# Mamba-2 mixer with int8 feed-forward on one core: the next chunk's token transposes, C.B product and B transpose moved ahead of this chunk's diagonal product

**Profile.** One profiled execution on the slowest core, in us unless ns is written; L12 is line 12 of the kernel. 1 busy time (PEld: TensorE's weight loads), 2 busy tenths in 40 slices (PEclk: granted clock), 3 DMA queues, 4 the chain that ended last, 5 costly groups with the idle time before them and its releaser, 6 DMA issues. The chain is left out here.

```text
span 2034.5 us, 30312 instructions
## 1 busy us (share of the span) xinstructions
PE 1929.3 (95%) x9704; PEld 1562.3 (77%) x9704; DVE 1530.5 (75%) x1847; ACT 1005.2 (49%) x2280; POOL 1148.2 (56%) x851
## 2 busy tenths in 40 slices
PE   6499999999999999999999999999999999998996
PEld 5378888888788878888788878887888788776885
DVE  7877787777687767778677757777776877796777
ACT  5355555454455545555545545554555555532431
POOL 3475647566555665665555645566557475742433
PEclk9799999999999999999999999999999999988998
DMA  2321212122122221221222112222112122201211
GB/s 102 110 100 69 86 67 83 63 76 78 46 74 71 73 83 67 79 72 68 67 78 76 60 55 73 81 73 79 67 68 81 63 92 67 89 21 42 73 46 42
DMA packets 55536, 145.63 MB, mean 72 GB/s; under 512 B 11841, under 2 KB 17089, under 8 KB 51266
## 3 DMA queue, kind: packets, MB, share of 16 engines
q1 hardware_dynamic: 55362, 143.46, 20.7%
HBM read 138.19 MB, written 5.25 MB: 71 GB/s over the span
## 5 line engine op out<-in xcount | busy, mean ns | idle before, releaser
L699 DVE SCALAR_TENSOR_TENSOR xch<-psum,cw,xch 128x1023 f32<-128x1023 f32 x180 | 229.7, 1276 | 240.1 <-ACT xch L522 240.0
L544 ACT ACTIVATE lm<-abc,tabs 128x128 f32<-128x128 f32 x1024 | 312.8, 388 | 42.1 <-POOL abc L422 37.3
L958 PE MATMUL psum<-xt_h,unit_wh 128*128 128x512 f32 x656 | 264.3, 403 | 39.9 <-issue 24.2
L476 POOL TENSOR_TENSOR xdt<-xtok,tabs 128x512 f32<-128x512 f32 x128 | 207.9, 1624 | 166.6 <-ACT xtok L549 166.6
L1096 PEld LDWEIGHTS psum<-xdt,lm 128*128 128x128 f32 x2048 | 249.8, 193 | 63.4 <-issue 52.3
L472 POOL TENSOR_TENSOR xdec<-xtok,tabs 128x512 f32<-128x512 f32 x112 | 149.5, 1335 | 248.5 <-ACT xtok L549 234.7
L958 PE MATMUL psum<-xt_l,unit_wh 128*128 128x512 f32 x656 | 261.5, 399 | 0.0
L958 PE MATMUL psum<-xt_h,unit_wl 128*128 128x512 f32 x656 | 260.9, 398 | 0.0
L1096 PE MATMUL psum<-xdt,lm 128*128 128x64 f32 x2048 | 244.7, 273 | 6.5 <-DVE lm L882 6.5
L882 DVE TENSOR_TENSOR lm<-lm,gb 128x1024 f32<-128x1024 f32 x128 | 187.5, 1465 | 62.0 <-ACT gb L551 41.7
L958 PE MATMUL psum<-gate_wh,xt_h 128*128 128x512 f32 x512 | 212.6, 415 | 0.7 <-ACT gb L551 0.7
(11 more groups left out here) (172 smaller groups left out, 4288.1 us busy)
## 6 DMA issues: line engine op xcount, KB each, us to landing
abc<-acs_scratch SPq DMA_DIRECT2D x128, 512.0 KB, 3.8
unit_raw<-w_unit SPq DMA_DIRECT2D x79, 256.0 KB, 2.6
raw<-w_out SPq DMA_DIRECT2D x16, 1026.0 KB, 5.0
raw<-w_gate SPq DMA_DIRECT2D x16, 1024.0 KB, 4.8
f_raw<-w_unit SPq DMA_DIRECT2D x20, 256.0 KB, 2.6
down_raw<-w_down SPq DMA_DIRECT2D x11, 256.0 KB, 2.8
acc<-x SPq DMA_DIRECT2D x2, 1024.0 KB, 6.5
tables_scratch<-xch SPq DMA_DIRECT2D x1, 2048.0 KB, 7.6
```

The lines of the kernel that those rows point to most:

```text
L476: pool.tensor_tensor(heads(xdt[:, :]), heads(xtok[:, :]), per_head(tb[:, 3, c, :]), ALU.mult).then_inc(sem["xdt"], 1)
L544: last = act.activation(lm[c % 2][:, h, :], abc[c % 2][:, h, :], ACT.Exp, bias=tabs[half][:, 0, c, h:h + 1])
L699: dve.scalar_tensor_tensor(dst[:, j:TOK], prod[:, 0:TOK - j], w[:, 3 - j:4 - j], dst[:, j:TOK], ALU.mult, ALU.add).then_inc(sem["tap"], 1)
L958: mm = pe.matmul(dst, a, b, start=(i == 0), stop=(i == n - 1))
```

**Starting point.**

| what | value |
|---|---|
| measured time, median of 3 | 2038.2 us (2036.19 to 2038.89) |
| span of the profiled execution | 2034.5 us |
| TensorE matmul busy over the span | 1929.3 us, 95% |
| VectorE / GpSimd / ScalarE busy | 75% / 56% / 49% |
| TensorE matmul busy from 200 to 1900 us | 1657.64 of 1700.00 us, granted clock 0.98 |
| idle of TensorE just before the diagonal product's matmuls, whole span | 6.5 us in all, ended by the masked decay matrix (L882) |
| idle of TensorE just before the unit projection's matmuls, whole span | 39.9 us in all, 24.2 us of it put down to issue |

**Computes.**

```python
proj = hidden_states @ in_proj_w.T            # gate, x/B/C, dt
hBC = silu(causal_conv4(x/B/C) + conv_b)
Gm = einsum('bclhn,bcshn->bclsh', Cch, Bch)    # C.B product of a chunk
M = Gm * exp(segment_sum(A_dt))                # decay matrix of each head
Y_diag = einsum('bclsh,bcshp->bclhp', M, xch)  # diagonal product
states = einsum('bclhn,bclhp->bchpn', B_decay, xch)
Y_off = einsum('bclhn,bchpn->bclhp', Cch, carried_states) * exp(A_cumsum)
y = Y_diag + Y_off + D * x
y = rmsnorm(y) * norm_w * silu(gate)
out = y @ out_proj_w.T
```

**Patch.** To_tokens ahead of the diagonal product.

The block that ends in `to_tokens`, with its three waits, is moved from behind the diagonal product to in front of the waits of the diagonal product. No instruction is added or removed, and no other engine's list changes.

```diff
                             pe.matmul(p_state, gb[:, 1, :], xdec[:, :], start=True, stop=True).then_inc(sem["states"], 1)
+                        if c < NCH - 1 or more:
+                            if c == NCH - 1:
+                                pe.wait_ge(sem["unit_done"], conv_no(unit_no(g, half, units(half, last))))
+                            if not start:
+                                pe.wait_ge(sem["zl"], n)
+                            pe.wait_ge(sem["gate_silu"], n + 1)
+                            to_tokens(n + 1, (c + 1) % NCH, (half + (c + 1) // NCH) % 2,
+                                      g + 1 if half == 1 and c == NCH - 1 else None)
                         pe.wait_ge(sem["mmat"], n + 1)
                         pe.wait_ge(sem["xdt"], n + 1)
                         if not start:
                             pe.wait_ge(sem["y"], n)
                         for h in range(HH):
                             hc = slice(h * HEAD_P, (h + 1) * HEAD_P)
                             mm = pe.matmul(p_ydiag[:, hc], lm[c % 2][:, h, :], xdt[:, hc], start=True, stop=True)
                         mm.then_inc(sem["ydiag"], 1)
-                        if c < NCH - 1 or more:
-                            if c == NCH - 1:
-                                pe.wait_ge(sem["unit_done"], conv_no(unit_no(g, half, units(half, last))))
-                            if not start:
-                                pe.wait_ge(sem["zl"], n)
-                            pe.wait_ge(sem["gate_silu"], n + 1)
-                            to_tokens(n + 1, (c + 1) % NCH, (half + (c + 1) // NCH) % 2,
-                                      g + 1 if half == 1 and c == NCH - 1 else None)
```

**Estimate beforehand.** TensorE was taken to bound the slots. Silu stalls of 8.1 us a half-group, times 16, gave 130 us; a copy added perhaps 8, vanishing waits and fewer units took about 10 back: +128 us, 2166 us, range 2142 to 2192.

**Effect.** Change in run time: +5.9%.

| | before | after |
|---|---|---|
| measured median | 2037.23 us (4 runs) | 2157.39 us (4 runs, 2154.35 to 2160.89) |
| ratio | | 1.0591, 95% interval 1.0576 to 1.0606 |
| span of the profiled execution | 2034.5 us | 2157.3 us |
| TensorE matmul busy | 1929.3 us, 95% | 1964.1 us, 91% |
| granted clock, mean | 0.975 | 0.974 |

What follows compares the result with a forecast made beforehand.

Steps and rivals of the forecast that it cites:

- TensorE bounds the slots, so a stall counts one for one: In the slots TensorE is busy 1657.64 of 1700 us, so an added stall lengthens the kernel almost one for one.
- The stall of each kind of slot: Ahead of the transposes, TensorE waits for gate_silu: 0.77 to 1.72 us a slot, 8.1 us a half-group, 130 us for 16.
- Fixed delays: Silu waits run from the end of the gate projection or the unit, so a later TensorE doesn't shrink them.
- The copy in chunk 7 of every second half-group: On VectorE a copy stands ahead of the silu step there, adding perhaps 8 us in all.
- The waits that vanish: Waits removed by the earlier C.B copy, with the last half-group's fewer units, take about 10 us back.
- smaller last half-group: The last half-group has fewer units; with the vanishing waits this takes about 10 us back.
- The sum: Whole kernel: 130 us of stalls, perhaps 8 us more, about 10 us back; net about +128 us, 2166 us.
- The chances: For the whole kernel: 0.02 faster, 0.01 within 0.2%, 0.97 slower.
- four pairs of rows that all pointed the same way: In chunks 2, 3, 7 and 0 the silu step ended 0.66, 0.57, 1.52 and 1.43 us after the diagonal product started.
- The strongest way to the other side: ScalarE and VectorE get tokens 1.7 us sooner, run ahead and hide the silu wait; TensorE's waits vanish; near 2030 us.

**Why the prediction was right, and where it was off.**

**The main cause.** The C.B product and the B transpose write the PSUM bank that holds the gate projection, so they must wait until VectorE's silu step has read the gate. In the old order TensorE did the 1.7 us diagonal product in that time. In the new one it stands still. The idle time of TensorE that ends with the silu step rose from 1.1 us to 101.2 us, and the kernel went from 2037.23 to 2157.39 us. A slot is one chunk of one half-group. The 16 slots of two half-groups make a group; six of the eight groups are iterations of a loop, and the first and the last are written out. With only that wait moved forward and all instructions in the old order, the kernel took 2127.0 us, and a loop iteration, from the end of its first silu step to that of its last, was 213.5 to 215.2 us, close to the changed kernel (mostly 214.6) and far from the old one (199.9). With only the x transposes moved, which write another bank than the gate and need no silu step, the kernel took 2035.2 us. With the whole block moved but waiting only for the tanh ahead of the silu step, it took 2068.6 us. In that kernel VectorE multiplied by the tanh in place of the gate.

The order has a small cost of its own. With the wait alone moved, a slot of chunk 1, 3, 4 or 6 grew by 0.7 us, with the whole change by 0.8 us. With the x transposes alone ahead, a loop iteration was 201.0 us, 1.1 us above the old one; shorter pauses where the loop jumps back hid that in the total.

The Trainium skill says in "PSUM — Partial Sum Buffer", section "PSUM bank collisions raise a hardware error", that PSUM has to be guarded by bank and partition quadrant, not by address. By that rule the wait would stay if the two results were put in other columns of the gate's bank. In this kernel they lie in the gate's own first 256 columns, so the address alone asks for the wait too. Every kernel here keeps the guard, and none gave the two results a bank of their own, so no run shows what happens without it. What the runs show is the price of waiting at this place, the 101.2 us.

**TensorE bounds the slots, so a stall counts one for one.** Right. It was busy 1657.64 of 1700 us between 200 and 1900 us; after the change it is busy 1587.31 us in the same window. In the kernel before, the silu steps of the slots run from 109 to 1832 us, so that window has a little of what follows them. The 100 us of new idle time, 35 us more of busy time without added work and 12 us less of older idle time make the 123 us by which the span grew.

**The stall of each kind of slot.** Read off as the time by which the silu step ended after the old start of the diagonal product, plus 0.2 us. Right to 0.13 us. The prediction had 0.77 us in chunks 1, 3, 4 and 6, 0.86 us in chunks 2 and 5, 1.72 us in chunk 7 and 1.63 us in chunk 0. From one silu step to the next, those of the first half of a loop iteration grew by 0.8, 0.88, 1.73 and 1.76 us. Of the 0.8 us in chunk 3, 0.71 us is the stall itself, the 0.57 us read off and 0.14 us from the end of the silu step to the transposes. The remaining 0.08 us is behind it: the moved block and the diagonal product, up to the output projection, take 2.51 us in the new order and 2.42 us in the old one. So the 0.2 us, meant for the semaphore and an exposed weight load, came out right in part by luck. The sum for a half-group of this kind was put at 8.1 us and is 8.4 us.

Four slots of one loop iteration were taken for all 16 half-groups. In the first and the last group, which are written out, most slots of chunks 1, 3, 4 and 6 stood idle for only 0.18 us in place of 0.55. The first group grew by 12.5 us and the last by 11.1 us, where a loop iteration grew by 14.7 us.

**Fixed delays.** The prediction said that a later TensorE wouldn't shrink them, since they hang on the end of the gate projection or of the unit. In the loop the stall of each kind of slot stayed the same from iteration to iteration, so it was right there, with one exception, the copy that follows.

**The copy in chunk 7 of every second half-group.** This is the term that was off. It was put at 8 us more in all, as a copy on VectorE stands ahead of the silu step there. The trace before already spoke against that size. These are a diagonal product of such a slot, the silu step that ended at 966.78, and the transposes:

```profile
964.97 1.90 PE L1096 MATMUL psum<-xdt,lm 128*128 128x64 f32 x16
966.11 0.67 DVE L902 SCALAR_TENSOR_TENSOR zg<-zg,psum 128x512 f32<-128x512 f32 x1
966.93 0.63 PE L991 MATMUL psum<-ident,xch 128*128 128x128 f32 x4
```

The silu step ended 1.81 us after the start of the diagonal product, 0.3 us later than in the other half, and TensorE already lost 0.2 us of that in the old order: the transposes started 1.96 us after the diagonal product, where 1.73 us is usual. In the changed kernel TensorE gets there later, so the copy is done before the tanh is:

```profile
1031.64 1.46 DVE L897 COPY bc<-bc_next 128x2048 f32<-128x2048 f32 x1
1033.51 0.69 DVE L902 SCALAR_TENSOR_TENSOR zg<-zg,psum 128x512 f32<-128x512 f32 x1 [0.40 <-ACT zg L665]
```

The silu step waits for the tanh again, as in the other half, and the idle time of TensorE ahead of the transposes is 1.50 us, that of every chunk 7. So the copy adds nothing. The second halves of the loop iterations, with the jump back, grew by 6.7 us on average, not by the 9.1 us of the prediction, and by 1.7 us less than undisturbed first halves; 1.2 us of that is the pause at the jump, which is no part of the slots' work.

**The waits that vanish.** Put at 10 us, together with a smaller last half-group. Idle time of older waits fell by 12 us, but not for the reason given. The wait for the decay matrix went from 6.5 to 1.9 us. With the silu wait alone moved it went to 0.6 us, so it needs no earlier C.B product to shrink. The pauses of TensorE where the loop jumps back to its next iteration went from 24.2 to 18.3 us in all, and these I didn't have in mind: I had thought of the earlier C.B product. With the silu wait alone moved they fell to 2.8 us. That the term had the right size is luck.

**The sum.** 128 us were forecast and 120 us measured. The copy that cost nothing was in it with 8 us. The closeness is partly luck. Sixteen half-groups at the measured 8.4 us would make 134 us. Of the rest, the first and the last group cost some 6 us less than two loop iterations would, the pauses at the jumps shrank by 5.9 us, and two iterations of the changed kernel took 6.5 us longer than the others, at stretches with the lower clock. With smaller differences this makes the 123 us of the two traces. The lower clock had no term in the sum, and the sum's 10 us stood for other waits than those that shrank. The chances (0.97 for slower) rested on TensorE being bound and on four pairs of rows that all pointed the same way.

**The strongest way to the other side** was that the other engines get the next chunk's tokens sooner, run ahead and hide the wait. It found nothing to shorten: with the x transposes alone ahead, an iteration was 201.0 us against 199.9.

**What to carry to other kernels.**

When a block is moved ahead of other work on the engine that bounds the kernel, list the waits that go with it and compare, slot by slot, when each is fulfilled with when the engine will now arrive; the difference times the number of slots is the cost. Here the forecast came within 7%, in part by luck. A product that needs nothing fresh is worth keeping between a PSUM bank's last write and its reuse, as cover for the engines that empty the bank. If part of a block doesn't need the late semaphore, that part can move alone at little cost (1.1 us in an iteration of 200 us here), but it pays only if someone waits for it.

**What the runs showed of the hardware.**

The turn of the loop over the groups, where it jumps back to the next of its six iterations, had a cost of its own that changed with edits that seem not to touch it. In the kernel before, TensorE stood still for 4.5 to 5.0 us at each of the five turns, as in this row of its timeline:

```profile
975.69 0.79 PE L958 MATMUL psum<-xt_h,unit_wh 128*128 128x512 f32 x1 [5.01 <-issue]
```

With the silu wait alone moved, four of the turns had 0.55 to 0.98 us and one showed none:

```profile
792.42 0.49 PE L958 MATMUL psum<-xt_h,unit_wh 128*128 128x512 f32 x1 [0.55 <-issue]
```

The first matmul behind the long pause took 0.79 us, and those that follow start 0.43 us apart; the usual distance is 0.23 us. The granted clock was at its lower level (1.2 GHz in place of 2.4 GHz) when TensorE started again after 5.01 us of standing still, and came back about 4 us later. Stretches of the kernel before, ahead of the pause, right behind it and later, have the granted clock in the third column from the end:

```profile
960.00:970.00 10.00, 9.93 (x56) 8.22 (x55) 9.72 (x12) 6.50 (x19) 8.64 (x6) 1.00 0.21 64
975.70:979.50 3.80, 3.80 (x9) 3.03 (x10) 0.33 (x1) 0.00 (x0) 2.52 (x2) 0.50 0.01 4
980.00:990.00 10.00, 10.00 (x57) 8.36 (x57) 4.83 (x6) 2.29 (x3) 0.00 (x0) 1.00 0.11 34
```

Behind the short pause of 0.55 us it was at the upper level. So a long turn can cost, beside its pause, some matmuls at the lower clock; the changed kernel's turn with a pause of 3.08 us had none. Lower stretches also came at places without a long pause: with the wait alone moved behind a stall of 1.41 us at 1017 us, and in the changed kernel at three places inside the groups, from 577.5 to 584.3, from 679.9 to 683.3 and from 819.8 to 823.2 us. This is the first:

```profile
577.46:584.29 6.83, 6.83 (x22) 5.72 (x22) 2.52 (x3) 2.89 (x9) 0.00 (x0) 0.50 0.00 0
```

The slots with these stretches grew by 3.2, 1.6 and 1.6 us more than others of their kind, which is why two groups of the changed kernel took 219.4 and 216.3 us in place of 214.6.

One of the queues that carry instructions differs too. This is its row on the page of the kernel before, with packets first:

```profile
q8 instruction: 91, 1.49, 0.3%
```

and on the page of the kernel with the wait alone moved:

```profile
q8 instruction: 86, 1.41, 0.3%
```

That is five packets fewer, as many as there are turns. The count doesn't order the kernels by their pauses, though. The one with the x transposes alone ahead has 86 and pauses of 2.7 to 3.9 us a turn, the one with the C.B product and B transpose ahead 91 and 1.5 to 2.6 us, both in two pieces; the one with the tanh wait 91 and 4.7 to 5.3 us. Code that has to be fetched when the loop jumps back, with an amount that depends on how the code lies, is the guess; no run isolated it. The kernel with the x transposes alone ahead owes its place to these turns: in the traces they are 10.6 us shorter in all than in the kernel before, and its span is only 0.3 us shorter. The Trainium skill says in "Runtime: NRT & Kernel Launch", section "Instruction fetch mechanics", that a taken branch to code outside the fetched window makes the engine stall until that code has been fetched. By that rule the turns are where such a pause would be, and the traces agree as to the place.
